# An attention block and a six-layer windowed transformer on one core: the gelu table named ahead of its wait, one of two clears on GpSimd, and new places in the order of the steps

## What was changed

Three edits. **The gelu table:** a function that loads a named set takes the set's number, and ScalarE's step `gate` loads set 10 (`GELU`) at its first chunk, ahead of the three waits. **The clear:** VectorE clears `k3[0]` alone; GpSimd clears `k3[1]` right after the four operations of the first `norm`, ahead of its wait for `selg`, and its copies of odd sequences' keys wait for that by `s_fill`. **The places:** nearly all numbers of both tables are new, `AFTER` goes from 33.9 to 33.6, `UNIT` from 0.69 to 0.76 and `EARLY` from 10.8 to 9.2.

```diff
-EXP_LN = 6
+EXP_LN, GELU = 6, 10
...
-    "mod": dict(tensor=-13.2, vector=-12.1, scalar=-15.2),
-    "xT": dict(tensor=-12.95, scalar=-12.75),
+    "mod": dict(tensor=-11.55, vector=-11.05, scalar=-15.85),
+    "xT": dict(tensor=-12.95, scalar=-12.8),
...
-AFTER, UNIT = 33.9, 0.69
-EARLY = 10.8
+AFTER, UNIT = 33.6, 0.76
+EARLY = 9.2
...
-    "swap": dict(sync=0.75),
+    "swap": dict(sync=0.55),
...
-    "scale": dict(tensor=3.1, vector=3.4),
+    "scale": dict(tensor=3.0, vector=3.1),
...
-    "prob_sums": dict(vector=0.4, gpsimd=0.5),
+    "prob_sums": dict(vector=0.6, gpsimd=0.5),
...
-    "fetch": dict(sync=1.9),
-    "values": dict(tensor=1.05, scalar=1.4, gpsimd=1.75, sync=1.35),
+    "fetch": dict(sync=1.5),
+    "values": dict(tensor=1.05, scalar=1.4, gpsimd=1.55, sync=1.45),
...
-    "product": dict(tensor=3.35, vector=3.45),
+    "product": dict(tensor=3.3, vector=3.45),
...
-                for k_ in k3:
-                    engine.memset(k_[:, :, :, :].bitcast(F32), 0.0).then_inc(s_k3z, 1)
+                engine.memset(k3[0][:, :, :, :].bitcast(F32), 0.0).then_inc(s_k3z, 1)
...
-        def load_exp_ln():
-
-            engine.add_instruction(mybir.InstLoadActFuncSet(name=nc.get_next_instruction_name(), act_func_set_id=EXP_LN,
+        def load_table(table):
+
+            engine.add_instruction(mybir.InstLoadActFuncSet(name=nc.get_next_instruction_name(), act_func_set_id=table,
                                                             engine=engine.engine))
...
                 n = DI_CHUNKS[c][1]
+                if c == 0:
+                    load_table(GELU)
                 if f:
                     act.wait_ge(*bank_b.full("down", f - 1))
...
-                pool.wait_ge(s_k3z, min(b, 1) + 1)
+                pool.wait_ge(s_k3z, 1)
+                if b:
+                    pool.wait_ge(s_fill, 7)
...
                 if n == 0:
+                    engine.memset(k3[1][:, :, :, :].bitcast(F32), 0.0).then_inc(s_fill, 1)
                     pool.wait_ge(s_a, 16 * 10)
```

More of the change, by code:

```diff
@@ L118 @@
 PLACES_A = {
-    "mod": dict(tensor=-13.2, vector=-12.1, scalar=-15.2),
-    "xT": dict(tensor=-12.95, scalar=-12.75),
-    "norm": dict(vector=-12.7, scalar=-10.3, gpsimd=-11.85),
-    "hT": dict(tensor=-9.8, scalar=-9.8),
-    "ct": dict(tensor=-9.25, scalar=-9.15),
+    "mod": dict(tensor=-11.55, vector=-11.05, scalar=-15.85),
+    "xT": dict(tensor=-12.95, scalar=-12.8),
+    "norm": dict(vector=-12.75, scalar=-10.45, gpsimd=-11.75),
+    "hT": dict(tensor=-9.85, scalar=-9.95),
+    "ct": dict(tensor=-9.4, scalar=-9.25),
     "rope": dict(tensor=-8.9, vector=-8.7),
[L125 to L128, removed]
+    "qk": dict(vector=-8.25),
+    "parts": dict(vector=-8.0, scalar=-8.4),
+    "v": dict(tensor=-4.7, vector=-4.5),
+    "pack": dict(tensor=-6.45, scalar=-6.55, gpsimd=-5.5),
     "maxima": dict(tensor=-2.6, vector=-2.4),
@@ L132 @@
     "weighted": dict(tensor=1.4),
-    "outputs": dict(scalar=3.0),
+    "outputs": dict(scalar=3.15),
     "divide": dict(tensor=3.45, vector=3.65),
[L135 to L138, removed]
+    "oT": dict(tensor=9.6, scalar=9.65),
+    "proj": dict(tensor=9.8, vector=10.0),
+    "norm2": dict(tensor=10.7, vector=10.85, scalar=11.05, gpsimd=10.8),
+    "rT": dict(tensor=12.6, scalar=12.65),
 }
@@ L191 @@
                                                  ("w1", 1)))
[L197 to L198 removed]
+AFTER, UNIT = 33.6, 0.76
+EARLY = 9.2
 START, UP = 7.6, 0.0
 PLACES = {
[L201 removed]
+    "shift_parts": dict(gpsimd=-0.35),
     "heads": dict(tensor=-0.3, vector=0.45, scalar=-0.1),
[L203 to L209 removed]
+    "swap": dict(sync=0.55),
+    "rotate": dict(gpsimd=1.5),
+    "square_sums": dict(tensor=-0.05, scalar=0.1),
+    "norms": dict(tensor=0.45, vector=0.85, scalar=0.7),
+    "norm_parts": dict(gpsimd=0.65),
+    "norm_rows": dict(tensor=1.3, scalar=1.2),
+    "scale": dict(tensor=3.0, vector=3.1),
     "mask": dict(scalar=-0.95),
@@ L212 @@
     "scores": dict(tensor=-0.45, vector=-0.15, scalar=0.15),
-    "prob_sums": dict(vector=0.4, gpsimd=0.5),
-    "blocks": dict(vector=1.0),
-    "move": dict(sync=1.25),
-    "fetch": dict(sync=1.9),
-    "values": dict(tensor=1.05, scalar=1.4, gpsimd=1.75, sync=1.35),
-    "apply": dict(tensor=2.65, scalar=2.85),
-    "product": dict(tensor=3.35, vector=3.45),
-    "shifted": dict(scalar=3.55),
-    "token_major": dict(tensor=4.15, scalar=4.8),
-    "statistics": dict(vector=5.35, gpsimd=6.15),
+    "prob_sums": dict(vector=0.6, gpsimd=0.5),
+    "blocks": dict(vector=0.9),
+    "move": dict(sync=1.35),
+    "fetch": dict(sync=1.5),
+    "values": dict(tensor=1.05, scalar=1.4, gpsimd=1.55, sync=1.45),
+    "apply": dict(tensor=2.65, scalar=2.95),
+    "product": dict(tensor=3.3, vector=3.45),
+    "shifted": dict(scalar=3.8),
+    "token_major": dict(tensor=4.35, scalar=4.45),
+    "statistics": dict(vector=5.1, gpsimd=6.15),
     "scaled": dict(scalar=6.5),
-    "feature_major": dict(tensor=6.65, scalar=7.0, gpsimd=7.25),
+    "feature_major": dict(tensor=6.7, scalar=7.1, gpsimd=7.1),
     "gate": dict(tensor=7.65, scalar=8.0),
-    "up": dict(tensor=7.95, vector=8.05),
-    "down": dict(tensor=9.3, vector=9.75),
-    "write_out": dict(tensor=11.1, vector=10.15, scalar=11.45, sync=12.0),
+    "up": dict(tensor=7.95, vector=8.1),
+    "down": dict(tensor=9.3, vector=9.7),
+    "write_out": dict(tensor=11.0, vector=10.3, scalar=11.15, sync=11.45),
 }
```

4 lines of the change are left out of this document (2 added, 2 removed).

## The program it belongs to

```python
h = layernorm(x) * (1 + ca) + sa
x = x + ga * attention(h)          # 16 heads of 8 features, all 512 x 512 scores, softmax
h = layernorm(x) * (1 + cb) + sb
r = h
for i in range(6):                 # 16 heads of 64 features, windows of 32 keys, rotary, l2 norms
    r = local_attention(shift_tokens(r), ...) + r
    r = ffn(shift_tokens(r), ...) + r        # layernorm, W1, a * gelu(gate), W2
x = x + gb * r
```

## The kernel as it stood

| what | value |
|---|---|
| median of 3 runs | 1947.02 us (1946.04 to 1949.22) |
| the profiled execution's own time | 1946.15 us |
| its span, first to last instruction | 1944.2 us |
| share of the span busy: PE, DVE, ACT, POOL | 92%, 85%, 61%, 66% |
| granted TensorE clock, mean | 0.981 |
| ACT_TABLE_LOAD at L1232 (Gelu) / at L1032 (named) | 24 / 25 |

### Its profile

How to read it: one execution, slowest core, us unless ns; L and a number is a source line. 1 busy time by engine, 2 the same in 40 slices (tenths; PEclk the granted TensorE clock), 3 DMA queues, 4 the chain that set the end, 5 groups by cost and what they waited for, 6 DMA issues and landing times.

```text
span 1944.2 us, 49754 instructions
## 1 busy us (share of the span) xinstructions
PE 1797.3 (92%) x19294; PEld 1229.8 (63%) x19294; DVE 1645.9 (85%) x2749; ACT 1189.2 (61%) x2142; POOL 1280.8 (66%) x1673
## 2 busy tenths in 40 slices
PE   6999998789999999999999999999999999999986
PEld 3444454366666667676666666666666767676764
DVE  6877785899889888998898889888988899889982
ACT  2566565456666566656665666566766666667664
POOL 3112112777788777877787777768877788787761
PEclk7999999899999999999999999999999999999998
DMA  2000010355455554555545555545555455555541
GB/s 75 1 1 6 6 40 18 129 182 180 156 175 169 178 173 161 175 183 171 171 162 180 167 175 168 180 154 171 174 178 168 161 172 188 173 171 174 185 157 61
DMA packets 190726, 275.65 MB, mean 142 GB/s; under 512 B 23262, under 2 KB 87324, under 8 KB 190236
## 3 DMA queue, kind: packets, MB, share of 16 engines
q1 hardware_dynamic: 188988, 270.48, 42.2%
q10 hardware_dynamic: 1504, 2.00, 0.3%
HBM read 72.11 MB, written 52.43 MB: 64 GB/s over the span
## 4 chain that ended last, share of the span: by engine, by line
DVE 31%; PE 28%; POOL 9%; issue 8%; ACT 6%; POOLq 0%; DVEq 0%; ACTq 0%
DVE turned L941 10%; DVE kz L961 10%; PE psum L563 5%; PE psum L565 4%; PE psum L564 4%; DVE rd L977 3%; PE psum L755 3%; PE psum L794 3%; PE psum L734 3%; PE psum L766 3%; DVE smax L968 3%; POOL u L1349 2%; DVE pt L985 2%; PE psum L700 2%; ACT L1232 2%
## 5 line engine op out<-in xcount | busy, mean ns | idle before, releaser
L941 DVE SCALAR_TENSOR_TENSOR turned<-psum,vecs,tabs 128x1024 f32<-128x1024 f32 x384 | 487.6, 1270 | 13.8 <-POOL u L1349 7.8
L1142 ACT ACTIVATE sq<-psum 128x512 f32<-128x512 f32 x384 | 226.7, 590 | 108.7 <-PE psum L565 108.7
L1349 POOL TENSOR_TENSOR qT<-turned,swapped 128x512 f32<-128x512 f32 x192 | 242.6, 1285 | 71.9 <-PE psum L734 69.7
L1349 POOL TENSOR_TENSOR u<-turned,swapped 128x512 f32<-128x512 f32 x192 | 242.3, 1284 | 41.6 <-DMA swapped<-turned 41.3
L1338 POOL TENSOR_TENSOR sdiff<-sdiff,rqs 128x512 f32<-128x512 f32 x192 | 201.2, 1048 | 98.3 <-DVE sdiff L973 97.0
L961 DVE TENSOR_TENSOR kz<-u,psum 64x512 f32<-64x512 f32 x384 | 259.3, 675 | 5.6 <-PE psum L722 2.9
L755 PEld LDWEIGHTS psum<-pxT,v 128*64 128x64 f32 x6144 | 194.7, 138 | 70.3 <-issue 65.9
L1321 POOL TENSOR_TENSOR px<-px,rd 128x512 f32<-128x512 f32 x192 | 202.0, 1052 | 36.4 <-DVE rd L979 34.7
L755 PE MATMUL psum<-pxT,v 128*64 128x64 f32 x6144 | 221.2, 225 | 2.5 <-DMA pxT<-scratch 1.6
L734 PE MATMUL psum<-kz,qT 128*32 128x128 f32 x6144 | 211.7, 276 | 5.4 <-DVE kz L961 4.5
L563 PE MATMUL psum<-xs_hi,wqk_hi 128*128 128x512 f32 x384 | 179.6, 468 | 38.1 <-DVE turned L941 33.8
(11 more groups left out here) (187 smaller groups left out, 3603.9 us busy)
## 6 DMA issues: line engine op xcount, KB each, us to landing
swapped<-turned SPq DMA_DIRECT2D x384, 256.0 KB, 2.8
scratch<-pt SPq DMA_DIRECT2D x192, 256.0 KB, 2.1
pxT<-scratch SPq DMA_DIRECT2D x384, 128.0 KB, 3.0
v<-v SPq DMA_DIRECT2D x192, 192.0 KB, 2.5
w_raw<-in_wqkv SPq DMA_DIRECT2D x36, 256.0 KB, 3.3
v<-v SPq DMA_DIRECT2D x144, 64.0 KB, 2.1
wo<-in_wo SPq DMA_DIRECT2D x12, 256.0 KB, 3.4
w_raw<-in_w SPq DMA_DIRECT2D x12, 170.5 KB, 2.9
```

The source lines that it names most:

```text
L941: engine.scalar_tensor_tensor(out=turned[:, n % NROT, :, :], in0=both, scalar=vec(("ks" if which else "qs", i)), in1=tabs[:, 2 * which:2 * ...
L1142: engine.activation(sq[:, n % NSQ, :], bank(n % 2), ACT.Square).then_inc(s_sq, 1)
L1349: engine.tensor_tensor(u[:, n % GT, :] if which else qT[:, m_, :], turned[:, n % NROT, 0, :], swapped[:, n % NSWAP, :], ALU.add).then_inc( ...
```

## A guess before measuring

TensorE bounds the first block; in the layers TensorE and VectorE are both near full. Terms 8.1 + 0.5 + 5.3 + 0 + 7.7 + 6 + 0.5 = 28.1 off 1946.15 gave 1918 us, range 1896 to 1942.

## Timing with the edit

Change in run time: -0.65%.

The changed kernel takes 1933.44 us (median of 4 runs, 1928.9 to 1937.22), the kernel before beside it 1946.53: ratio 0.9935, 95% interval 0.9919 to 0.9951. So it is faster, by 13 us where 28 were forecast. The profiled execution took 1935.08 us, its span 1932.9.

A forecast was written before the change was run, and what follows sets the result against it.

The forecast's parts named there:

- clear: Start: one VectorE clear fewer lets the first `rope` start near 18.9 us, GpSimd's clear hidden by `selg`'s load; 8.1 us gained.
- gelu table: ScalarE's gate: loading the table ahead of the waits hides it only where idle precedes the load; 0.5 us for all 24.
- scale between gates and ups: Layers: the `scale` fills TensorE's idle hole after the gates, saving 0.23 us in each of 23 units; 5.3 us.
- product ahead of down: Layers, TensorE: product and `down` swapped end together at the same moment as before; 0, bounds 5 us either way.
- sums behind product and scale: Layers, VectorE: product and `scale` done first partly fill the wait for the exponential; 0.35 us in 22 units, 7.7 us.
- swap ahead of values: Layers, SyncE: issuing the swap earlier shortens GpSimd's wait for swapped rows, six times 1.0 us on the chain; 6 us.
- rest, seam: First-block and remaining layer exchanges 0; at the seam to the layers VectorE has one more tile done, 0.5 us gained.
- Rival 3: Layers: late sums delay GpSimd's division and what follows, losing 34 us; 1972, or 1955 with half the places hit; chance 0.10.
- Rival 1: Only the start is won; in the layers each closed hole opens one elsewhere; 1938 us, chance 0.22.

The follow-up runs named there:

- the clear later: Changed kernel with GpSimd's clear of `k3[1]` moved from ahead of the cast of `selg` to behind it; ratio to the kernel before 0.9892.
- halves turned: Changed kernel with each `scale` doing partitions 64 to 127 first and 0 to 63 last, no order of steps changed; ratio to the kernel before 0.9861.
- clear later with sums first: Changed kernel with GpSimd's clear behind the cast of `selg` and VectorE's sums ahead of product and `scale` again; ratio to the kernel before 0.9864.
- kernel with both stalls removed: Changed kernel, all its places kept, with GpSimd's clear behind the cast of `selg` and each `scale`'s upper half first; 1914.5 us, ratio 0.9829.
- sums between: Changed kernel with GpSimd's clear behind the cast of `selg` and VectorE's sums behind the product but ahead of the `scale`; ratio to the kernel before 0.9840.

## Looking back

### Why the prediction was wrong in size

The time fell, and within the range, but by half of what the sum gave; three steps of the sum were wrong. Measured, from ratios to 0.993 (0.001 is 1.9 us) and the traces:

| term | forecast | measured |
|---|---|---|
| clear | 8.1 | 3.6 at the first rope; 2.9 as a time |
| gelu table | 0.5 | not told apart from nothing |
| scale between gates and ups | 5.3 | 4 (ratio), 4 to 8 (units) |
| product ahead of down | 0 | 8 (ratio), 4 to 9 (units) |
| sums behind product and scale | 7.7 | a loss: 8 (ratio), 1 to 5 (units) |
| swap ahead of values | 6 | 4 (ratio), about 0 to 4 (units) |
| rest, seam | 0.5 | not told apart from nothing |

1. *"GpSimd's clear ... is hidden by that load."* The step failed. It weighed the clear against GpSimd's own queue and asked nothing of VectorE beside it: `mod`'s operations at 9.17 to 9.72 lay in the same stretch. Its own mark said so: "a `rope` after 22 us proves that step wrong"; it came at 23.30. Without the stall it came at 18.3 to 19.2 in six kernels, forecast 18.9, and the clear later is 0.004 faster (7 us; the intervals leave some 3 to 12). So the 8.1 was right at the first rope for a clear that holds nobody.
2. *"product, `scale` and sums end about 0.2 us sooner than before."* The step failed in sign. The wait for `px` vanished from the list as forecast, but the order puts the sums straight behind a `scale`, where VectorE's instructions no longer overlap: 0.12 to 0.15 us in each of four blocks. With the halves turned alone the units are 0.45 to 0.65 us shorter, 9 to 14 us over 21 units. The step's size was not far off where nothing holds the sums: against clear later with sums first (0.9864, units 64.11), the two kernels with late sums and without this stall (0.9829 and 0.9840, units 63.97 and 63.92) stand 5 to 7 us lower by ratios whose intervals overlap, 3 to 4 us by the units. Rival 3's mechanism, late division, shows in the waits (76.5 for 34.7), but with the halves turned that wait is still 71.7 and the 0.5 us are back; it is not what costs.
3. *"Turned around, product and `down` end together at the same moment as before ... I take 0."* A mis-sized term: it is worth 4 to 9 us, around or above its bound of 5. Undone, VectorE waits 2.78 us in front of that product; in the changed order it waits 1.39 for `down`, having done the addition and the sums behind it ahead of that wait. The step counted the addition only. The price was measured with the sums late; with the sums first no run shows it.

The swap was sized above what the runs show of it (0 to 4 us), the scale about right. Rival 1 ("each hole that is closed opens one elsewhere") is 4.5 us from the result, the forecast 15, but not for its reason: the holes did close by 0.75 us per unit. The kernel with both stalls removed and every place of the change kept is at 1914.5, 30 us under the kernel before beside it: the forecast missed two stalls, one beside GpSimd's clear and one inside the new order itself. That 30 comes so near to 28.1 is partly luck: the product that was taken at nothing gives about 8, and makes up for the swap and the table. This kernel and the one with the sums between (1912.79) are the fastest here and not told apart.

### What to carry to other kernels

When work moves to another engine, look at what every engine does *beside* its new place, by the form of each operation, not only at the queue it joins. When an order is changed to close waits, add up the engine's time outside its waits too: if the idle falls and the busy time of the same instructions rises, look at how far each starts before or after the end of the one ahead. Try to let an operation on half the partitions end on the half that its successors start on; here that was worth 0.5 us per unit in one order and nothing in another.

### What the runs showed of the hardware

- A 128x8192 clear on GpSimd (6.93 us) held VectorE's TENSOR_SCALAR on 128x8 for 5.12 us; SCALAR_TENSOR_TENSOR on the same data took 0.17 beside it, and VectorE's own clear its usual 6.88.
- Successive VectorE instructions without a wait mostly overlap by 0.08 us; behind a change of the start partitions the next begins 0.01 to 0.03 after the end. Turning the halves of the `scale` around (384 instructions) was worth 0.5 us of a 64 us unit where the sums stand behind it, and nothing where they stand ahead.
- The same code of the first block ended at 327.2 to 330.9 us in eight traces: a difference below 4 us there can't be put down to an edit. It goes with TensorE's clock: a granted 0.96 up to 325 us in the four that ended by 328.5, 0.94 or 0.95 in the four that ended later.
